# Audio tower: products on zeros between the first tokens, token weights and tokens in smaller transfers, new instruction orders

### What does this kernel compute?

```python
A = tanh(x @ W.T + W_b + b)
scores = A @ V.T + V_b
# windows of 4 frames at stride 2 -> 127 windows
w = softmax(scores[:, idx], axis=-1)
h = einsum('bpl,bplt->bpt', w, x[:, idx]) @ P.T + P_b
# attention: 12 heads of 64 rank, one shared latent
latent = layernorm(h) @ basis.T
scores = einsum('bnr,hrs,bms->bhnm', latent, head_mats, latent) / 8
h = h + softmax(scores) @ values(layernorm(h))
# experts: 8 routed (top 2 of the top 2 groups) and one shared, silu gated
x2 = layernorm(h)
h = h + sum_e cw[e] * (silu(x2 @ w1[e].T) * (x2 @ w3[e].T)) @ w2[e].T + shared
```

### What was edited?

The token stage's parameters come as two transfers (the weights alone first, the row of score weights third), the tokens of clips 2 and 3 come singly, and the tokens stand earlier in the list of transfers. The eight products on zeros become 22, twelve ahead of the first token layer and ten between the first layers and window scores. VectorE and not GpSimd clears `max_rows`, and the first spreading of maxima waits for that. All four engines get a new order of the same work from the token stage to the first third of the expert products, with new banks and new waits for them; the last expert products (from the twelfth on) keep their order. In the orders below only the beginning is shown: in TensorE's list pooling of clip 0 goes ahead of the token layers of clips 3 to 7, and attention of clips 0 and 1 (through `max_scores`) ahead of the pooling of clips 3 to 7.

```diff
-LOADED_WITH = (0, 1, 2, 2, 4, 4, 6, 6)
+LOADED_WITH = (0, 1, 2, 3, 4, 4, 6, 6)
...
+    "idle": (0, 1, 2, 3, 4, 5, 6, 7, 0, 0, 0, 0, 1, 1, 1, 1, 1, 2, 2, 2, 2, 0),
...
-        tok_params = sb("tok_params", [128, 3 * D + 1])
-        w_tok_s = tok_params[:, 0:2 * D].rearrange("p (t d) -> p t d", t=2)
-        v_tok_s = tok_params[:, 2 * D:3 * D]
-        vb_s = tok_params[:, 3 * D:3 * D + 1]
+        tok_params = sb("tok_params", [128, 2 * D])
+        w_tok_s = tok_params[:].rearrange("p (t d) -> p t d", t=2)
+        score_params = sb("score_params", [128, D + 1])
+        v_tok_s = score_params[:, 0:D]
+        vb_s = score_params[:, D:D + 1]
...
+                if n == 0:
+                    sp.wait_ge(s["rows_set"], 1)
...
+            def load_score():
+
+                sp.dma_start(score_params[:], score_pack).then_inc(s["score_params"], 16)
...
             load_params()
             load_shifts()
+            load_score()
             load_frames(0, 1)
+            load_tokens(1, 1)
             load_pooled()
-            load_tokens(1, 1)
             load_frames(1, 1)
+            load_tokens(2, 1)
+            load_frames(2, 1)
             load_attn()
             load_heads()
-            load_tokens(2, 2)
-            load_frames(2, 2)
+            load_tokens(3, 1)
+            load_frames(3, 1)
             load_tokens(4, 2)
...
-                    (shift_ones[0:1, :], SHIFT), (shift_ones[64:65, :], SHIFT), (max_rows[:], 0.0))):
+                    (shift_ones[0:1, :], SHIFT), (shift_ones[64:65, :], SHIFT))):
...
-                    pool.wait_ge(s["tok_params"], 16)
+                    pool.wait_ge(s["score_params"], 16)
...
+            mark_lower()
             weigh_tokens(0)
-            mark_lower()
             weigh_tokens(1)
             spread_diagonals(0)
+            join_band(0)
             weigh_tokens(2)
-            join_band(0)
+            spread_diagonals(1)
             weigh_tokens(3)
-            spread_diagonals(1)
+            join_band(1)
...
             tanh(2)
             window_exp(1)
+            copy_pooledT(0)
             tanh(3)
+            window_exp(2)
+            copy_h(0)
             tanh(4)
-            window_exp(2)
-            copy_pooledT(0)
+            copy_pooledT(1)
+            copy_h(1)
             window_exp(3)
+            copy_pooledT(2)
+            window_exp(4)
+            copy_z1T(0)
+            copy_h(2)
             tanh(5)
-            copy_h(0)
-            window_exp(4)
-            copy_pooledT(1)
-            tanh(6)
-            copy_h(1)
-            copy_pooledT(2)
-            tanh(7)
-            copy_h(2)
-            copy_pooledT(3)
-            copy_z1T(0)
             copy_z1T(1)
             copy_lat(0)
-            copy_h(3)
             copy_lat(1)
-            copy_pooledT(4)
-            copy_z1T(2)
+            tanh(6)
+            tanh(7)
...
             dve.memset(zeros, 0.0).then_inc(s["zeros_set"], 1)
+            dve.memset(max_rows[:], 0.0).then_inc(s["rows_set"], 1)
...
             score_sums(0)
             window_max(0)
             score_sums(1)
-            make_heads()
             window_max(1)
             score_sums(2)
-            score_sums(3)
+            make_heads()
             window_max(2)
-            window_max(3)
-            measure_gate()
-            score_sums(4)
             window_recip(0)
             norm_stats(0, 0)
-            score_sums(5)
+            score_sums(3)
             norm_mean(0, 0)
+            score_sums(4)
+            window_recip(1)
+            window_max(3)
+            norm_stats(0, 1)
+            norm_apply_1(0)
+            norm_mean(0, 1)
+            measure_gate()
             window_max(4)
+            window_recip(2)
+            norm_apply_1(1)
             measure_w2(0)
             measure_w2(1)
             measure_w2(2)
-            window_recip(1)
+            value_copy(0)
             measure_w13(0)
             measure_w13(1)
-            norm_stats(0, 1)
             measure_w13(2)
-            norm_mean(0, 1)
+            score_sums(5)
+            value_copy(1)
+            norm_stats(0, 2)
+            measure_w13(3)
+            norm_mean(0, 2)
             score_sums(6)
-            measure_w13(3)
-            window_recip(2)
-            norm_apply_1(0)
-            norm_apply_1(1)
-            norm_stats(0, 2)
+            window_max(5)
             measure_w13(4)
-            norm_mean(0, 2)
             measure_w13(5)
+            score_sums(7)
...
-            def warm_banks():
-
-                for m in range(8):
-                    pe.matmul(banks[m][:, 0:GW], zeros[:, 0:128], zeros, start=True, stop=True)
+            def idle_product(n, *free):
+
+                bank_free(free)
+                pe.matmul(bank("idle", n)[:, 0:GW], zeros[:, 0:128], zeros, start=True, stop=True)
...
-            warm_banks()
+            idle_product(0)
+            idle_product(1)
+            idle_product(2)
+            idle_product(3)
+            idle_product(4)
+            idle_product(5)
+            idle_product(6)
+            idle_product(7)
+            idle_product(8)
+            idle_product(9)
+            idle_product(10)
+            idle_product(11)
             token_layer(0, 0)
+            idle_product(12)
             token_layer(1, 0)
+            idle_product(13)
+            idle_product(14)
+            idle_product(15)
+            idle_product(16)
             token_layer(0, 1)
             token_layer(1, 1)
+            idle_product(17)
             window_scores(0)
+            idle_product(18)
+            idle_product(19)
+            idle_product(20)
+            token_layer(0, 2)
+            token_layer(1, 2)
+            idle_product(21, ("win_exp", 1))
             window_scores(1)
-            token_layer(0, 2, ("win_exp", 1))
-            token_layer(1, 2)
-            token_layer(0, 3)
+            pool_frames(0)
+            pooled_layer(0)
+            window_scores(2)
+            token_layer(0, 3, ("win_exp", 2))
             token_layer(1, 3)
             token_layer(0, 4)
             token_layer(1, 4)
-            token_layer(0, 5, ("win_exp", 2))
-            window_scores(2)
-            pool_frames(0)
+            pool_frames(1, ("h_copied", 1))
+            token_layer(0, 5, ("win_exp", 3))
+            pooled_layer(1)
             window_scores(3)
+            pool_frames(2)
+            window_scores(4)
+            first_transposes(0, ("win_exp", 4))
+            pooled_layer(2)
             token_layer(1, 5)
-            pooled_layer(0)
-            token_layer(0, 6, ("win_exp", 4))
-            window_scores(4)
-            pool_frames(1, ("h_copied", 1))
+            token_layer(0, 6, ("z1T_copied", 1))
+            first_transposes(1, ("h_copied", 3))
+            latent_layer(0, ("win_exp", 5))
+            value_layer(0)
+            value_layer(1, ("lat_copied", 1))
+            latent_layer(1)
+            token_layer(1, 6)
+            token_layer(0, 7, ("lat_copied", 2))
+            token_layer(1, 7)
             window_scores(5)
-            token_layer(1, 6)
-            pooled_layer(1)
-            token_layer(0, 7, ("win_exp", 5))
-            pool_frames(2)
-            token_layer(1, 7)
-            pooled_layer(2)
-            pool_frames(3, ("h_copied", 2))
-            first_transposes(0)
+            queries(0, ("val_done", 2))
+            queries(1)
+            max_scores(0, 0, ("win_exp", 6))
+            max_scores(1, 0)
+            pool_frames(3, ("q0_copied", 2))
+            pool_frames(4, ("q1_copied", 2))
+            pooled_layer(3)
+            pooled_layer(4)
+            max_scores(0, 1, ("max_done", 2))
             window_scores(6)
-            first_transposes(1, ("h_copied", 3))
-            pooled_layer(3)
-            latent_layer(0)
-            latent_layer(1)
-            value_layer(0)
-            value_layer(1, ("lat_copied", 2))
-            pool_frames(4, ("h_copied", 4))
-            first_transposes(2)
+            max_scores(1, 1, ("max_done", 4))
             window_scores(7)
-            turn_amax()
-            pooled_layer(4)
-            latent_layer(2, ("val_done", 2))
-            queries(0, ("win_exp", 6))
-            queries(1, ("lat_copied", 3), ("win_exp", 7))
-            queries(2, ("win_exp", 8), ("h_copied", 5))
-            max_scores(0, 0, ("q1_copied", 1))
-            pool_frames(5, ("q0_copied", 2))
-            max_scores(1, 0, ("max_done", 1), ("q0_copied", 3))
-            max_scores(0, 1, ("q1_copied", 3))
-            max_scores(1, 1, ("max_done", 2))
-            pooled_layer(5)
-            pool_frames(6, ("max_done", 3))
-            max_transpose(0, ("max_done", 5))
-            first_transposes(3)
-            first_transposes(4, ("max_done", 6))
+            first_transposes(2, ("h_copied", 5))
+            turn_amax(("max_done", 6))
+            max_transpose(0)
+            pool_frames(5)
```

(252 more changed lines are left out.)

419 lines of the change are left out of this document (143 added, 276 removed), and 8 rows, old and new, of the table BANK.

### What does the profiler show before the change?

The page is one execution under the profiler, slowest core; times in us unless marked ns, Lnnn a source line. Parts: engine busy times, 40 slices in busy tenths (PEclk is TensorE's granted clock), DMA queues, the critical chain, the costliest instruction groups (busy, mean ns, idle before and its releaser), DMA issues.

```text
span 162.1 us, 3785 instructions; the slowest of 8 cores (157.2 to 162.1 us)
## 1 busy us (share of the span) xinstructions
PE 148.8 (92%) x1307; PEld 107.9 (67%) x1307; DVE 102.0 (63%) x301; ACT 95.4 (59%) x242; POOL 87.1 (54%) x147
## 2 busy tenths in 40 slices
PE   7487799999999999999999999999999999999930
PEld 2267799999989866787676546646754465855620
DVE  0003612689868996898547898864689774645550
ACT  3012033544483799973777889796847467667630
POOL 7335038786475132324413151989855669879660
PEclk9999999999999999999999999999999999999995
DMA  4999999300000000000000000000000003000003
GB/s 100 177 243 234 230 277 379 134 0 2 2 6 0 1 5 1 4 0 1 5 1 4 5 5 0 0 0 4 0 0 4 2 0 82 20 0 2 0 4 96
DMA packets 3960, 8.22 MB, mean 51 GB/s; under 512 B 643, under 2 KB 2171, under 8 KB 3941
## 3 DMA queue, kind: packets, MB, share of 16 engines
q1 hardware_dynamic: 3829, 7.77, 18.1%
q10 hardware_dynamic: 112, 0.20, 0.5%
HBM read 7.17 MB, written 0.78 MB: 49 GB/s over the span
## 4 chain that ended last, share of the span: by engine, by line
PE 77%; DMA 8%; ACT 4%; DVE 3%; SPq 2%; issue 2%; POOL 1%; POOLq 1%; DVEq 0%; ACTq 0%
PE psum L1444 68%; DMA xT<-in_x_t 8%; PE psum L1602 3%; PE psum L1612 2%; PE psum L1624 1%; PE psum L1517 1%; ACT silu L736 1%; ACT L669 1%; DVE res L1173 1%; POOL inner_lo L492 1%; DVE inner L1154 1%; POOLq L87 1%; DVE row_max L1118 1%; PE psum L1574 1%; ACT L736 1%
## 5 line engine op out<-in xcount | busy, mean ns | idle before, releaser
L1444 PE MATMUL psum<-z2T,w_hi 64*128 64x508 f16 (+1 forms) x144 | 32.4, 379 | 0.1
L492 POOL TENSOR_TENSOR inner_lo<-inner,inner_hi 128x254 f16<-128x254 f32 x36 | 23.2, 670 | 7.6 <-ACT inner_hi L749 7.5
L1154 DVE SCALAR_TENSOR_TENSOR inner<-psum,inner_scale,silu 128x254 f32<-128x254 f32 x36 | 15.6, 474 | 14.5 <-ACT silu L736 13.1
L1444 PE MATMUL psum<-tok_params,xT 96*128 96x192 f32 (+1 forms) x64 | 17.8, 440 | 4.1 <-DMA xT<-in_x_t 4.1
L479 POOL TENSOR_TENSOR res<-res,pair 127x384 f32<-127x384 f32 x17 | 17.0, 1001 | 6.5 <-ACT pair L726 6.2
L1444 PE MATMUL psum<-z2T,w_lo 64*128 64x508 f16 (+1 forms) x72 | 20.4, 376 | 0.0
L1444 PE MATMUL psum<-w_hi,inner_hi 128*127 128x192 f16 x72 | 18.3, 254 | 1.0 <-POOL inner_lo L492 1.0
L1444 PEld LDWEIGHTS psum<-tok_params,xT 96*128 96x128 f32 (+1 forms) x64 | 15.5, 267 | 5.5 <-DMA tok_params<-in_tok_pack 3.2
L1118 DVE TENSOR_REDUCE row_max<-psum 127x3 f32<-127x381 f32 x32 | 15.9, 542 | 3.3 <-PE psum L1444 3.1
L1444 PE MATMUL psum<-w_hi,inner_lo 128*127 128x192 f16 x72 | 17.7, 246 | 0.0
L1444 PE MATMUL psum<-w_lo,inner_hi 128*127 128x192 f16 x72 | 17.7, 246 | 0.0
(11 more groups left out here) (133 smaller groups left out, 319.5 us busy)
## 6 DMA issues: line engine op xcount, KB each, us to landing
w_raw<-in_w SPq DMA_DIRECT2D x3, 576.0 KB, 16.9
xT<-in_x_t SPq DMA_DIRECT2D x3, 392.0 KB
frames<-in_x SPq DMA_DIRECT2D x3, 386.0 KB, 12.8
w_raw<-in_w SPq DMA_DIRECT2D x1, 864.0 KB, 15.0
head_params<-in_heads SPq DMA_DIRECT2D x1, 416.0 KB, 11.7
frames<-in_x SPq DMA_DIRECT2D x2, 193.0 KB, 7.7
out<-res SPq DMA_DIRECT2D x1, 336.0 KB, 2.6
out<-res SPq DMA_DIRECT2D x2, 168.0 KB, 2.1
```

What stands on the lines that cost most here:

```text
L492: pool.tensor_tensor(inner_lo[:, half_, part], inner[:, half_, part], inner_hi[:, half_, part], ALU.subtract).then_inc(s["inner_lo_done"], 1)
L1154: dve.scalar_tensor_tensor(inner[:, half_, part], h_bank(n, 1)[:, part], inner_scale[:], silu[:, half_, part], ALU.mult, ALU.mult).then_in ...
L1444: return pe.matmul(out_, lhsT, rhs, start=start, stop=stop)
```

### How fast was the old version?

| what | value |
|---|---|
| time, median of 3 | 163.0 us (162.48 to 163.22) |
| the profiled execution's own time | 163.88 us |
| span of its slowest core, core 3 | 162.1 us (cores 157.2 to 162.1) |
| TensorE busy (matmuls) | 148.8 us, 92% of the span |
| VectorE busy | 102.0 us, 63% |
| ScalarE busy | 95.4 us, 59% |
| GpSimd busy | 87.1 us, 54% |
| transfers | 8.22 MB |

### What did the forecast say?

TensorE was taken to bound the kernel, busy without pause from clips 2 and 3's tokens on. Terms: 2.0 + 4.3 - 0.7 (clip 3's later tokens) - 0.9 = 4.7 us, less about 1.2, leaving 3.5: 159.5 us, range 157.3 to 162.3.

### Did it help?

Change in run time: +4.0%.

The changed kernel took 169.8 us (median; 169.5 to 171.4) against 163.0 before: ratio 1.040, 95% interval 1.036 to 1.045. It is slower by 4%, and the time lies outside the range of 157.3 to 162.3. A time is that of the slowest of eight cores, and here the cores differ.

The account below looks back on a forecast made before the run.

Parts of the forecast that it names:

- The tokens of clip 2 land earlier: Transfers: with about 0.9 MB less ahead, clip 2's tokens alone should land near 14 us.
- a pause ahead of clip 4's tokens: TensorE: clips 4 and 5 land no earlier, near 21.5 us, giving a pause of 0.9 us, counted against the gain.
- kept busy by zeros it should be near the higher one: TensorE, 28 token products from 18.24 us: 203 ns each at the higher level, 5.7 us instead of 7.69, gaining 2.0 us.
- the 5.7 of the sum: TensorE's 28 token products from 18.24 us, priced at 203 ns each, against 7.69 us before.
- 4.3 us of work moved ahead: TensorE ahead of clip 3's tokens: clip 2's layers 1.6, clip 0's pooling 1.14 and pooled layer 0.82, one window score 0.73.
- less 1.2: About 1.2 us taken off the 4.7 sum: TensorE running ahead meets busy VectorE and chains over ScalarE and GpSimd.
- The strongest other side: Attention of clips 0 and 1: TensorE waits on maxima and normalisation, 5 us or more, ending at 164; slower given 0.08.

### Why was the prediction wrong?

**What was right.** The tokens of clip 2 land earlier: TensorE starts on them at 10.9 to 13.9 us (forecast: near 14), where the joint ones let it start at 14.2 to 18.2. Pooling and pooled layer of clip 0 and one more window score do come ahead of clip 3's layers, and a pause ahead of clip 4's tokens, forecast at 0.9 us, was 0.9 to 1.4 on five of eight cores. The first zeros raise the clock: four token products of clip 0 take 0.82 us.

**The step that failed: the clock, "kept busy by zeros it should be near the higher one", a gain of 2.0 us.** The zeros were to hold TensorE's clock up until the tokens of clips 2 and 3. It was priced on one core, and as if the clock held on all. Four zeros, 1.02 us, stand ahead of clip 1's tokens, and on the slowest core the wait behind them lasted another 1.86 us. There the clock fell from 2.4 to 1.2 GHz at about 11 us and came back only at about 28, with TensorE busy for nearly all of that time. Eight token products took 2.77 us there and 1.57 on a core that kept its clock; at the pooling of clip 1 this core was 8.1 us behind the other, of which 2.0 are the later landing of tokens, and it ended 8.2 behind (167.6 against 159.4). That is the main cause of the measured 169.8 us. In each of four executions one to three of eight cores had a mean clock of 0.940 to 0.942 and spans of 167.5 to 167.9 us, beside 160.2 in the median of the cores at 0.98 or more. On another core (166.4 us) the fall came at about 14 us, after a wait of 1.68 us ahead of clip 2's layers. With 17 more products on zeros in the two pauses, no core fell there and the time went down to 166.6 us, although these products put off real work (median core 162.9 us). With 14 zeros fewer, all eight cores worked low and the time was the same, 169.5: the slowest core was no slower.

The 2.0 us themselves were taken too low. They rest on 203 ns a product, the mean of a group of only four. At the higher level throughout, a run of all 28 took 5.03 us, not the 5.7 of the sum, so the term would be 2.7 against the 7.69 of before.

The Trainium skill says in "TensorE: Matmul & The Clock Gate" (section "HAM oscillation — how this bites in real kernels") that waits for transfers let the clock fall, so that the work behind them starts slowly. The trace agrees for the early falls: the one at 11 us follows the wait of 1.86 us. A later one, at 44 us in the kernel with 17 more zeros, had no wait ahead of it. The same page (section "What's actually happening") puts the penalty of the ramp to the higher level at under 1% of a typical kernel's span. That is said of the ramp at the start; here one later fall cost about 6 of 160 us (8.1 less 2.0), near 4%.

**Why the same fall cost little before.** In the kernel before the clock was low, too: on all cores from 11 us at the latest until 19 to 24 us. But in that time TensorE mostly waited for tokens, and then it had 28 token products in one unbroken run, in which the clock rose on every core profiled. The change brings real work into the low stretch and breaks the run: its tokens come one by one, and its orders put window scores (two columns each), pooling and pooled layers between the layers. That work kept TensorE busy, and the clock stayed low until the 16 products of clips 3 and 4 or the pooling behind them. The part of the single transfers was measured with the orders of before: with all of the change but the orders the kernel took 168.9 us, three cores at 165.5 to 166.3 us staying low until 38 to 40 us behind a run broken by a wait of 0.5 to 1.7 us (two more cores had a break of 0.4 and 1.1 us and came back before it); with nothing altered but the tokens and frames of clips 2 and 3 joint again it took 163.1 us, and all cores were up by 25 us. The new orders with joint transfers were not tried, so how the cost divides between orders and transfers in the changed kernel itself stays open. By the lists either is enough to break the run.

**The second step that failed: 4.3 us of work moved ahead would come out at the end, less 1.2.** Where the clock held, it did not. The changed kernel's cores with a clock of 0.98 or more span 159.0 to 162.0 us. With all of the change but its orders, the cores at 0.98 or more (12 of 48) span 155.7 to 157.1 us: the new orders, with their banks and waits, cost 4 us between the medians (160.2 and 156.1). With 17 more zeros in both it is 6 us (162.9 and 156.9). The kernel before with nothing added but the 22 zeros gives 156.0 and 156.3 us on the two profiled cores that kept the clock. The trace shows where most of it lies on the changed kernel's core of 159.4 us. From 60 to 145 us TensorE idles 2.9 us in the new orders and 0.2 in the old. The largest waits are one of 1.0 us, ended at 94.1, for ScalarE, which in the new order runs the first Silu between the exponentials of clips 6 and 7 and reloads its table behind it (1.28 us at 91.9; the old order has this reload too, and there TensorE waits for nothing), and one of 0.8 us, ended at 123.7, for VectorE, which in the new order ranks the experts of the second group (117.2 to 121.4 us) ahead of the gating of the seventh expert product. Chain and waits name these two; they were not undone one by one.

**The strongest other side** was put as stalls of 5 us or more from the new orders, on maxima and normalisation, and a time of 164 us. Waits are there, about 3 us on one core, but the largest two are for the exponentials and for the expert sums. The rest came over the clock, which the prediction used as a gain and never as a risk.

### What carries over to other kernels?

Where the time is that of the slowest of several cores, a gain that holds on five of eight is none: price the core whose transfer comes last, and look at spans and clocks of all cores. A pause ahead of a long dense run cost little more than itself: in the kernel before with 22 zeros, the cores that fell there span 157.0 to 160.3 us beside 156.0 and 156.3. Pauses split up and moved into light work left TensorE at half clock for 13 to 27 us of real work on the cores that were hit worst. Before an early start is bought with smaller transfers, ask whether the next data will be there when it ends, and fill a pause with products on zeros only up to the length that the slowest core has, since on the others they delay real work (12 took 2.73 us). Here no number of zeros that was tried beat the kernel before with the new orders or the single transfers: each time was 166 us or more in the median.

### What did the runs show of the hardware?

- Busy is not enough to bring the clock back. On one core TensorE was busy 10.00 of 10 us from 28 to 38 us with window scores, pooling and single token layers, at a granted clock of 0.50 throughout. In the unbroken run of 28 token products it rose on every core profiled (unbroken in the weight loads as well).
- Nor is busy enough to keep it. With the new orders and 17 more zeros, two cores fell at about 44 us with no wait ahead: TensorE had been busy 3.93 of 4 us on small products. They were low for 3 to 4 us and ended near 2 us behind the others.
- A mean clock can hide a core that works low. In the kernel with eight zeros a core of 167.6 us has 0.989, because its record shows no fall in the first 30 us, while eight token products take 2.92 us there beside 1.57 on a core at the higher level.
- The same program falls on different cores in different executions, with the waits for tokens: they range from nothing to 1.86 us ahead of clip 1's layers in one execution of the changed kernel.
- A broken run was not always fatal: with the orders of before and single transfers one core was at the full clock again by 18 us, within the first 16 token products and ahead of the wait of 0.79 us that parted them from the other 12; another, with 16 and 12 products and a wait of 0.47 us between them, stayed low until 40 us. How likely a fall or a rise is, these few executions do not tell.
